# Attention with rotary positions: the cast of the rotated k's first part moves from slot 10 to slot 11 on ScalarE

### What does this kernel compute?

```python
q = split_heads(x @ Wq.T); k = split_heads(x @ Wk.T); v = split_heads(x @ Wv.T)   # 16 heads of 8
q = _apply_rope(q)                       # t * cos + rot * sin
k = _apply_rope(k)
scores = jnp.einsum('bhtd,bhsd->bhts', q, k) * scale
scores = jnp.where(causal[None, None], -jnp.inf, scores)
attn = jax.nn.softmax(scores, axis=-1)
out = jnp.einsum('bhts,bhsd->bhtd', attn, v)
return out.transpose(0, 2, 1, 3).reshape(B, T, N_HEADS * HEAD_DIM) @ Wo.T
```

### What does the change do?

The first cast of k (w = 1, part 0) is issued by ScalarE in slot 11 instead of slot 10: it comes after the copy of y of slot 10 and after the exps of slot 11. The casts of q (slots 6 and 8) and the second cast of k (slot 13) stay, and POOL keeps its order: it adds k's rotated value in slot 9 and subtracts in slots 10 and 13, behind the mask of the slot.

```diff
-                        for w, part_slots in enumerate(((6, 8), (10, 13))):
+                        for w, part_slots in enumerate(((6, 8), (11, 13))):
                             if live(g) and n in part_slots:
                                 take_part(g, w, part_slots.index(n))
```

### What did one profiled run look like?

How to read it: one execution, slowest core, us unless ns; L and a number is a source line. 1 busy time by engine, 2 the same in 40 slices (tenths; PEclk the granted TensorE clock), 3 DMA queues, 4 the chain that set the end, 5 groups by cost and what they waited for, 6 DMA issues and landing times.

```text
span 1312.5 us, 29304 instructions
## 1 busy us (share of the span) xinstructions
PE 1197.5 (91%) x10116; PEld 736.6 (56%) x10148; DVE 1060.9 (81%) x2940; ACT 849.6 (65%) x1572; POOL 748.2 (57%) x1066
## 2 busy tenths in 40 slices
PE   4999999887879998999999999998799999999997
PEld 2666666665544444444444444442577777777775
DVE  4788786766998888999899989997688777787763
ACT  4556665565468877888788878887345455454543
POOL 4555555566655566666666666646454454544533
PEclk9999999999889989999899999999899999999999
DMA  7100000003225555555555545531200101111010
GB/s 198 35 1 1 1 1 1 3 9 113 69 79 147 146 151 154 160 163 165 150 164 159 158 146 162 164 103 52 42 18 17 33 17 22 28 17 33 18 29 21
DMA packets 90487, 103.46 MB, mean 79 GB/s; under 512 B 20388, under 2 KB 64868, under 8 KB 90340
## 3 DMA queue, kind: packets, MB, share of 16 engines
q1 hardware_dynamic: 90340, 101.59, 27.1%
HBM read 45.88 MB, written 46.69 MB: 71 GB/s over the span
## 4 chain that ended last, share of the span: by engine, by line
PE 56%; DVE 16%; issue 7%; DMA 7%; POOL 6%; ACT 5%; SPq 2%; POOLq 0%; DVEq 0%; ACTq 0%
PE ps L1335 6%; PE ps L1281 5%; PE ps L1923 4%; PE ps L1913 4%; PE ps L1903 4%; PE ps L1830 4%; PE ps L1876 4%; PE ps L541 3%; DMA att_stacks<-att_laid_out 3%; PE ps L1838 2%; PE ps L1295 2%; ACT att_e L1199 2%; PE ps L1396 2%; DMA att_prep<-att_prep 2%; PE ps L1823 2%
## 5 line engine op out<-in xcount | busy, mean ns | idle before, releaser
L1199 ACT ACTIVATE att_e<-ps 128x512 f32<-128x512 f32 x640 | 349.5, 604 | 60.7 <-PE ps L1281 57.3
L1140 POOL TENSOR_SCALAR_AFFINE_SELECT att_e<-att_e 128x512 f32<-128x512 f32 (+1 forms) x320 | 174.2, 546 | 163.2 <-ACT att_e L1199 161.3
L1281 PE MATMUL ps<-att_stacks 50*128 50x384 bf16 (+3 forms) x1024 | 220.9, 307 | 35.9 <-ACT att_e L1199 22.4
L1295 PE MATMUL ps<-att_stacks 48*128 48x384 bf16 (+3 forms) x1024 | 216.3, 309 | 8.7 <-DVE att_top L1013 3.9
L1335 PE MATMUL ps<-att_e,att_v 128*32 128x256 f32 (+2 forms) x2560 | 210.1, 401 | 4.2 <-POOL att_e L1140 2.3
L1281 PEld LDWEIGHTS ps<-att_stacks 50*128 50x128 bf16 x1024 | 66.3, 95 | 216.1 <-issue 101.0
L1010 DVE TENSOR_REDUCE att_top<-ps 128x2 f32<-128x1024 f32 x128 | 155.3, 1217 | 30.2 <-PE ps L1315 27.9
L1012 DVE TENSOR_REDUCE att_top<-ps 128x2 f32<-128x768 f32 x128 | 121.4, 949 | 13.5 <-PE ps L1315 10.5
L1677 POOL TENSOR_TENSOR att_stacks<-att_stacks,att_prep 128x512 f32<-128x512 f32 x64 | 82.3, 1297 | 49.3 <-DVE att_stacks L1558 43.5
L1315 PEld LDWEIGHTS ps<-att_future_bf 64*128 64x128 bf16 x1280 | 75.2, 97 | 25.6 <-issue 2.4
L1513 DVE TENSOR_REDUCE moe_top<-ps 128x1 f32<-128x512 f32 x128 | 84.4, 681 | 2.5 <-PE ps L1823 2.2
(11 more groups left out here) (194 smaller groups left out, 2766.5 us busy)
## 6 DMA issues: line engine op xcount, KB each, us to landing
att_stacks<-att_laid_out SPq DMA_DIRECT2D x128, 192.0 KB
att_o_laid<-att_o_groupT SPq DMA_DIRECT2D x64, 256.0 KB, 3.5
att_laid_out<-att_prep SPq DMA_DIRECT2D x32, 384.0 KB, 3.0
att_prep<-att_prep SPq DMA_DIRECT2D x64, 128.0 KB, 2.4
att_laid_out<-att_prep SPq DMA_DIRECT2D x32, 256.0 KB, 3.1
x<-in_x SPq DMA_DIRECT2D x16, 256.0 KB, 3.0
att_laid_out<-att_prep SPq DMA_DIRECT2D x32, 128.0 KB, 2.9
att_o_heads<-att_o_laid SPq DMA_DIRECT2D x16, 256.0 KB, 3.5
```

Source lines behind the costliest of these rows:

```text
L1140: nc.gpsimd.affine_select(blocks, blocks, pattern, ALU.is_ge, 0.0, 0, -1).then_inc(causal_ok, 1)
L1199: nc.scalar.activation(e[:, j, i * N:i * N + N], ps[:, BK_SCORE + i, :], ACT.Exp, scale=DH ** -0.5).then_inc(exp_ok, 1)
L1281: last = nc.tensor.matmul(ps[:, BK_SCORE + i, c:c + N - tile * P], k_stack[rows, u, pair, tile * P:tile * P + P], q_stack[rows, u, pair, t ...
L1295: nc.tensor.matmul(top_bank(n, i)[:, c:c + (qt + 1) * P], q_stack[rows, u, head // 2, qt * P:qt * P + P], k_stack[rows, u, head // 2, 0:(q ...
```

### How long did it take before?

| what | before |
|---|---|
| median of three runs | 1311.57 us |
| profiled execution | 1314.21 us, span 1312.5 us, mean granted TensorE clock 0.975 |
| busy: TensorE / VectorE / ScalarE / POOL | 1197.5 / 1060.9 / 849.6 / 748.2 us |
| the score matmuls (L1281), idle before them | 35.9 us, of which 22.4 behind the exps (L1199) |
| the cast (L1208) | 64 of them, median 620 ns |
| the attention's steps with exps | from about 375 to 925 us, 16 steps of some 35 us |

### What was expected?

Steps were taken as bound by TensorE's 20 slots and the preparation of a later batch's k, meeting at the step boundary. The sum -6 x 1.2 + 8 x 0.7 = -1.6 us gave about 1310 us, range 1299 to 1319.

### Faster or slower?

The kernel now needs 0.61% more time.

| | before | changed |
|---|---|---|
| median | 1311.24 us (16 runs, 1307.84 to 1319.87) | 1321.54 us (16 runs, 1310.76 to 1329.87) |
| ratio, 95% interval | 1 | 1.0061 (1.0040 to 1.0083) |
| profiled execution | 1314.21 us, span 1312.5, clock 0.975 | 1311.33 us, span 1309.6, clock 0.982 |

What follows compares the result with a forecast made beforehand.

Steps and rivals of the forecast that it cites:

- The exps of slot 11 begin sooner and TensorE's wait for them goes.: ScalarE, slot 11: with the cast behind them, the exps begin about 2.1 us sooner; TensorE had waited 2.50 us.
- Six steps, those in which ScalarE waits long for POOL's rotated sum, gain 1.2 us each.: Steps where ScalarE idles 1.62 us before the cast: the cast hardly moves, POOL loses nothing; -6 x 1.2 us.
- The late POOL chain binds the other eight steps, at 0.7 us each.: Steps with the sum almost in time: cast 1.1 us later, POOL's mask and last subtraction 0.7 us late; +8 x 0.7.
- A boundary wait was priced as idle time alone.: A step's first score matmul waits for its stack loads: TensorE arrives earlier and waits for the DMA; loads 4.39 us.
- The strongest other way that the forecast named: At step boundaries, the late POOL chain binds every step: 14 x 0.7 = 10 us, 1321 us; slower by over 0.5%: 0.24.

Runs made afterwards that it cites:

- changed twice: The changed kernel profiled in the first measurement, 1321.54 us, and again with no edit, 1322.0 us.
- the three trial kernels: POOL's first subtraction a slot later in the kernel before, 1322.44 us; in the changed kernel, 1321.62 us; norm operations earlier in the changed kernel, 1315.96 us.

### Why was the prediction wrong?

The forecast was 1310 us, in effect no change; the changed kernel took 1321.5 us, slower by 0.6%. The main cause is POOL's chain: with ScalarE's cast of the first part of k issued behind the exps of slot 11, POOL waits 1.32 us for it, where before it stood still for 0.38 us (for the cast) and 0.40 us (for the exps). Its last subtraction of k comes 0.5 us later, and the store and the loads behind that subtraction, which bring k into the stacks that the next step's matmuls read, end every step (a step handles one batch). TensorE's waits for the stack loads at the step boundaries rose from 5.8 to 25.9 us, while those for the exps fell from 22.4 to 5.4 us. That the POOL chain alone can do this is shown: with the cast left where it was and only POOL's first subtraction of k made one slot later, the kernel took 1322.4 us. That undoing POOL's lateness helps is shown too: with the late cast kept and POOL's gap filled with four small operations of the layer norm, the kernel took 1316.0 instead of 1322.0 us.

Step by step:

- *The exps of slot 11 begin sooner and TensorE's wait for them goes.* Right, and nearly complete (22.4 to 5.4 us).
- *Six steps, those in which ScalarE waits long for POOL's rotated sum, gain 1.2 us each.* About right where it was traced. Five of the 12 steps traced in both kernels were of this kind: ScalarE had waited 1.4 to 1.8 us for the sum. They gained 4.99 us together in one profile of the changed kernel and 6.52 us in the other, 1.0 and 1.3 us each. That the size fits is in part luck: before, just these five steps held a stretch at TensorE's lower clock, which the forecast did not price.
- *The late POOL chain binds the other eight steps, at 0.7 us each.* Here the forecast failed. The mechanism is right: in steps without a stretch at the lower clock the last subtraction came 0.5 us later, and the median step grew by 0.5 us, from 33.45 to 33.95 us. But the term was too small: the other seven of the 12 traced steps lost 6.75 and 8.46 us together, 1.0 and 1.2 us each, more than the five gained. Two of the seven carry 4.9 and 5.5 us of this: in each profile one with a boundary wait of 3.3 to 3.5 us, and one with a stretch at the lower clock. All 14 steps end on the DMA now, which makes the boundary wait, by then 0.9 to 3.5 us long, the place where every delay shows. By the forecast's terms the 12 steps would have become 5 x 1.2 - 7 x 0.7 = 1.1 us shorter; they became 1.8 and 1.9 us longer.
- *A boundary wait was priced as idle time alone.* Behind some of the long ones the clock falls as well. In the changed kernel TensorE waited until 612.75 us, and worked at the lower level, 1.2 GHz, from 614 us on, where behind a wait of 1.30 us it kept 2.4 GHz:

```profile
612.75 0.39 PE L1281 MATMUL ps<-att_stacks 50*128 50x512 bf16 x1 [3.49 <-DMA att_stacks<-att_laid_out]
```

```profile
614.00:620.00 6.00, 6.00 (x40) 2.58 (x40) 2.60 (x3) 2.45 (x5) 2.05 (x3) 0.51 0.19 58
543.00:549.00 6.00, 5.50 (x59) 2.36 (x59) 4.54 (x6) 3.69 (x8) 2.77 (x5) 1.00 0.57 181
```

The second fence gives stretch, length, busy time of PE, PEld, DVE, ACT and POOL, then the granted clock (0.51 and 1.00). The two steps with the longest boundary waits lasted 36.29 and 36.88 us, the wait included, against 34.13 us for the same step before. The Trainium skill's page "TensorE: Matmul & The Clock Gate", section "HAM oscillation — how this bites in real kernels", describes DMA waits between bursts of matmuls that send the clock back down; this trace agrees where the wait was 3.49 us and where it was 2.36 us; behind the other boundary waits of that profile, 0.93 to 2.30 us, the clock stayed. But the kernel before lost its clock in the same way behind waits of 1.6 to 2.65 us for the exps, and the median of the mean clocks of whole executions is 0.973 in both kernels. At a mean clock of 0.976 the kernel before took 1308.5 to 1309.8 us, the changed kernel 1316.6 to 1320.8 us. So the clock moved its place; it is not the difference.

The strongest other way that the forecast named, the late POOL chain binding every step at 10 us and 1321 us, is what happened: every step ends on that chain, and the median is 1321.5 us. That the number fits so closely is luck in part: it took 0.7 us for every step, and the traced steps ran from a gain of 2.5 us to a loss of 2.75 us. It was given too small a chance, because the loss was priced by the lateness of the last subtraction alone, with one load time for all steps.

Open: in the profiles the 12 steps differ by only 1.8 and 1.9 us, where 14 steps have to make up 10 us. There the changed kernel had the better clock (0.98 and 0.99 against 0.97): 14.4 and 11.2 us of the 12 steps lay at the lower level, against 24.8 us before. An estimate from these: half the clock for 10 to 14 us more cost the kernel before up to 5 to 7 us there. Outside the 12 steps the six profiled executions (before, changed twice, and the three trial kernels) took from 893 to 904 us, so one profile each cannot place 10 us. How the 10 to 12 us between the medians divide over the steps of a typical execution was not profiled. Nor is it settled why filling POOL's gap gave back only half; TensorE's 11.9 us of waiting for POOL's mask in that kernel (4.7 us in the changed one) is one candidate, untested by itself.

### What carries over to other kernels?

Before an operation is moved back on an engine that waits, look at who waits for its result: on an engine that works in order, one late operand holds up everything queued behind it. Here these were POOL's mask and the layer norm, which do not need the cast, and behind them the last subtraction. A wait of 22 us that can be removed is worth only the slack of the next limit; before, eight boundary waits of up to 1.3 us already told that the stack loads ended eight of the steps. When two chains meet at a boundary, price the longer one in every step, and with its spread: the forecast took one load time of 4.39 us, and in the first profile of the changed kernel the same loads took 3.7 to 5.2 us on the chain of waits.

### What did the runs show of the hardware?

How long TensorE had idled did not alone decide whether its granted clock fell: in the first profile of the changed kernel the clock stayed at 2.4 GHz behind waits of 2.24, 2.27 and 2.30 us and fell behind one of 2.36 us; in the second it stayed behind waits of 2.38 and 2.40 us and fell behind one of 1.59 us; in the kernel before it fell behind one of 1.62 us. The landing of the same loads also varied: in one step of the changed kernel they took 5.18 us on the chain of waits and in another 4.15 us, and the longest boundary wait, 3.49 us, came behind the former.
